# Keys, values, folding and mixing product moved from the first stage into the first edge pass, on half a ring of gathered rows; look-ups the other way

## The diff under test

The first stage keeps the norm, the product with `W_neigh` and the choice of the 32 largest; it stores the turned tiles (`t_xnT`) instead of `t_xn`. The constants for later stages and the zeroing of the sum table are issued in its loop, and the look-ups are made there, one pair of tiles behind. Keys, values and `dots` are made in the first half of the first edge pass, one tile for each 16 chunks; the fold comes in the middle; the product with `w_mix`, added to `x` and `bout`, is made in the second half and stored as `t_r1`, which the third stage reads. Inverse roots for this go from GpSimd to ScalarE and VectorE. The first pass gathers into 24 slots instead of 48, to leave room for the weights; row indices are written one group of eight chunks ahead instead of two.

```diff
+RING1 = 24
+LAPS = RING // RING1
+TRIO = 3
+NA = -(-NT // TRIO)
+assert LAPS * RING1 == RING and 2 * NA == NI and NA * TRIO == NT + 1
...
-        xn_T = view(reg, 0, KD, P2)
...
-        psZ = [psA[0], psA[1], psB[0], psB[1]]
+        psZ = [psA[0], psA[1], psB[0][:, 0:512], psB[0][:, 512:1024]]
...
+            def tables(g):
+
+                if g == 0:
+                    sp.wait_ge(lk, 1)
+                    sp.dma_start(tc[:, :, 0:P], c_dst).then_inc(lk_st, 16)
+                    sp.wait_ge(lk, 3)
...
+                if 4 <= g < 4 + len(loads) // 2:
+                    for dst_ap, src_ap in loads[2 * (g - 4):2 * (g - 4) + 2]:
+                        bring(dst_ap, src_ap, loaded)
+                if 14 <= g < 19:
+                    at = MORE + (g - 14) * ZPART * P
+                    sp.dma_start(t_sum[at:at + ZPART * P, :].rearrange("(r p) c -> p r c", p=P),
+                                 zrow[:, :].unsqueeze(1).to_broadcast([P, ZPART, D1])).then_inc(zeroed, 16)
...
+            for g in range(NG):
+                store_turned(g)
+                if g < NG - 1:
+                    load(g + 1)
+                tables(g)
+                if g > 0:
...
-                    sp.dma_start(nbuf(s, 0, D), a["x"][tile_rows(t), :]).then_inc(ld[s], 16)
-                    sp.dma_start(nbuf(s, 256, D), t_xn[tile_rows(t), :]).then_inc(ld[s], 16)
+                    sp.dma_start(nbuf(s, 0, D), t_r1[tile_rows(t), :]).then_inc(ld[s], 16)
...
-                for s in range(2):
-                    need(po, "P1", "sq_red", 2 * g + s + 1)
-
-                    nc.gpsimd.tensor_tensor(nbuf(s, 4160, 8), nbuf(s, 4144, 8), half[:, 0:8],
-                                            ALU.pow).then_inc(sg["rstd_kv"], 1)
+                else:
...
+                look_up(g)
...
-            def gather_pass(table_, i0):
+            def gather_pass(table_, i0, ring):
 
                 def body(it):
                     for h in range(GPI):
                         po.wait_ge(idx_ok, i0 + it * GPI + h + 1)
                         po.nop(nofuse=True)
                         for k in range(8):
+                            slot = (h * 8 + k) % ring
                             nc.gpsimd.indirect_dma_start(
-                                out=GR[:, h * 8 + k, 0:D], out_offset=None, in_=table_[:, :],
+                                out=GR[:, slot, 0:D], out_offset=None, in_=table_[:, :],
                                 in_offset=bass.IndirectOffsetOnAxis(ap=sidx[:, h, k:k + 1], axis=0)
-                            ).then_inc(g_sem[h * 4 + k // 2], 16)
+                            ).then_inc(g_sem[slot // TRIO], 16)
                 plain_groups(po, NI, body)
 
 
-            po.wait_ge(ones_ok, 1)
-            gather_pass(t_hs, 0)
+            po.wait_ge(ring_ok, 1)
...
+            gather_pass(t_hs, 0, RING1)
...
-                    need(pe, "P1", "ev_b", t)
-                    for n in range(2):
-                        for k in range(KD):
-                            last = mm(psB[0][:, n * 512:(n + 1) * 512], nbuf(s, 512 + k * P, P),
-                                      s_wkv[:, k, n * 512:(n + 1) * 512], start=(k == 0), stop=(k == KD - 1))
...
-            def mix_tokens(p):
-                for s in range(2):
-                    landed(pe, "P3", s, p)
-                need(pe, "P3", "xT_sb", 2 * p)
-                pe.nop(nofuse=True)
-                flip_wide(psA[0], 256).then_inc(sg["xT_ps"], 2)
-                need(pe, "P3", "xT_sb", 2 * p + 2)
-                need(pe, "P3", "var_ok", 2 * p)
-                for s in range(2):
-                    for k in range(KD):
-                        last = mm(psA[1][:, s * D:(s + 1) * D], xn_T[:, k, s * P:(s + 1) * P], w_mix[:, k, :],
-                                  start=(k == 0), stop=(k == KD - 1))
-                last.then_inc(sg["mm_a"], 2)
...
+            def keys_values(t, j, n, it):
+
+                if n == 0:
+                    pe.wait_ge(xT_in[j], 16 * it + 16)
+                    need(pe, "GA", "ev_b", t)
+                for k in range(KD):
+                    last = mm(psB[1][:, n * 512:(n + 1) * 512], side_xT[j][:, k * P:(k + 1) * P],
+                              s_wkv[:, k, n * 512:(n + 1) * 512], start=(k == 0), stop=(k == KD - 1))
+                if n == 1:
+                    last.then_inc(sg["mm_b"], 1)
+
+            def dot_products(t):
+                need(pe, "GA", "v_ok", t + 1)
+                need(pe, "GA", "dots_ok", t)
+                for p in range(PAIRS):
+                    last = mm(psT[1][:, p * P:(p + 1) * P], side_v[:, p * P:(p + 1) * P],
+                              side_kv[:, p * P:(p + 1) * P], start=True, stop=True)
+                last.then_inc(sg["dots_ps"], 1)
+
...
+            def mix_product(t, j, landed_):
+                pe.wait_ge(xT_in[j], landed_)
+                need(pe, "GB", "res_ok", t)
+                for k in range(KD):
+                    last = mm(psT[1][:, 0:D], side_xT[j][:, k * P:(k + 1) * P], w_mix[:, k, :],
+                              start=(k == 0), stop=(k == KD - 1))
+                last.then_inc(sg["mm_a"], 1)
...
+            def keys(it, cc):
+
+                h, j, t = cc // 8, cc // 16, TRIO * it + cc // 16
+                if h % 2 == 0 and cc % 8 in (1, 3):
+                    keys_values(t, j, cc % 8 // 2, it)
+                if h % 2 == 0 and cc % 8 == 5:
+                    dot_products(t - 1)
...
+            def body(it, beside):
                 for cc in range(RING):
                     c = it * RING + cc
                     if cc % 8 == 0:
                         pe.wait_ge(sel_ok, it * GPI + cc // 8 + 1)
-                    if cc % 2 == 0:
-                        pe.wait_ge(g_sem[cc // 2], it * 32 + 32)
+                    if cc % TRIO == 0:
+                        pe.wait_ge(g_sem[cc % RING1 // TRIO], 48 * LAPS * it + 48 * (cc // RING1) + 48)
                     if not (isinstance(c, int) and c < 4):
                         pe.wait_ge(sum_sb, c - 3)
-                    sum_chunk(psZ[cc % 4], cc % B, cc).then_inc(sum_ps, 1)
-            plain_groups(pe, NI, body)
+                    sum_chunk(psZ[cc % 4], cc % B, cc % RING1).then_inc(sum_ps, 1)
...
+            def keys_values(t):
+                need(act, "GA", "mm_b", t + 1)
+                need(act, "GA", "dots_ps", t)
+                need(act, "GA", "sq_red", t)
+                cp(side_kv, psB[1][:, :])
+                fn(side_sq, psB[1][:, :], ACT.Square).then_inc(sg["ev_b"], 1)
+
+            def root(t):
+                need(act, "GA", "sq_red", t + 1)
+                need(act, "GA", "v_ok", t)
+                fn(side_root, side_prod, ACT.Sqrt).then_inc(sg["rstd_kv"], 1)
+
+            def keys(it, cc):
+                t = TRIO * it + cc // 16
+                if cc % 16 == 6:
+                    keys_values(t)
+                if cc % 16 == 11:
+                    root(t)
...
+            def look_up(p):
+
+                v.wait_ge(lk_in, 32 * p + 32)
+                if not isinstance(p, int):
+                    v.nop(nofuse=True)
+                tiles = bass.ds(2 * p, 2)
+                for s in range(2):
+                    near(stt(match[:, s, :], found[:, s, 1:P], nid[:, 0, bass.ds(2 * p + s, 1)],
+                             found[:, s, P + 1:2 * P], ALU.is_equal, ALU.mult), True)
+                link(nc.vector.tensor_copy(look[:, 3, tiles], found[:, :, P]))
+                link(red(look[:, 2, tiles], match, AX.X, ALU.max))
+                tt(look[:, 5, tiles], found[:, :, 0], nid[:, 0, tiles], ALU.is_equal).then_inc(lk_ok, 1)
+                v.wait_ge(lk_ok, 2 * p + 2)
+
+            def chunks_of(p):
+
+                v.wait_ge(act_step, 2 * p + 2)
+                link(ts(lookf[:, :], look[:, 1, bass.ds(2 * p, 2)], C - 2.0, 0.0, ALU.add, ALU.max))
...
+                for r in range(TOPK_ROUNDS):
+                    for s in range(2):
+                        near(nc.vector.max(m8[s], h[s] if r == 0 else wk[s]), True)
+                    for s in range(2):
+                        near(nc.vector.match_replace(wk[s], m8[s], h[s] if r == 0 else wk[s], NEG), True)
+                    if r == 0 and not last_pair:
+                        tokens(g + 1)
+                for s in range(2):
+                    second(s)
+                    stored(v, "P1", "b", s, g)
+                    stt(nbuf(s, 1280, D), wk[s], NEG, h[s], ALU.is_equal, ALU.mult).then_inc(sg["hs_ok"], 1)
+                if not (isinstance(g, int) and g == 0):
+                    look_up(g - 1)
+                chunks_of(g)
...
+            def squares(t):
+                need(v, "GA", "ev_b", t + 1)
+                link(red(side_var, heads(side_sq), AX.X, ALU.add))
+                link(ts(side_var, side_var, 1.0 / L0_DH, LN_EPS, ALU.mult, ALU.add))
+                need(v, "GA", "rstd_kv", t)
```

(220 more changed lines are left out.)

589 lines of the change are left out of this document (265 added, 324 removed).

## The computation

```python
xn = _layernorm(x, axis=-1)
# graph term: the 32 largest of each row, summed over the edges of a target, by its degree
h_self, h_neigh = xn @ W_self, xn @ W_neigh
summed = segment_sum(_maxk(h_neigh, 32)[src], dst)
gnn = h_self + summed / maximum(deg, 1)
# linear attention, 8 heads of 64
q, k, v = split(xn @ Wqkv.T)                  # k, v normalised over each head's 64
dots = einsum('bhnd,bhne->bhde', k, v)        # over all nodes
mix = (einsum('bhnd,bhde->bhne', q, dots) / n) @ Wout.T + bout
x = x + gnn + mix
```

## Baseline

| what | value |
|---|---|
| time, median of 3 runs | 7562.3 us (7558.89 to 7565.52) |
| the profiled execution: its own time, its span | 7570.35 us, 7568.6 us |
| TensorE, VectorE, ScalarE, GpSimd busy, share of the span | 78%, 43%, 36%, 53% |
| chain of work that ended last: largest line | GpSimd, gather L900, 43% |
| first stage, 200 to 300 us: TensorE, VectorE, GpSimd busy | 66.70, 69.11, 22.12 us of 100 |
| first edge pass, 1200 to 1600 us: TensorE, VectorE, GpSimd busy; granted clock | 270.88, 51.03, 305.19 us of 400; 0.66 |
| third stage, 3000 to 3200 us: TensorE busy; granted clock | 190.59 us of 200; 1.00 |

### Its profile

One profiled execution on the slowest core, in us unless ns is written; L12 is line 12 of the kernel. 1 busy time (PEld: TensorE's weight loads), 2 busy tenths in 40 slices (PEclk: granted clock), 3 DMA queues, 4 the chain that ended last, 5 costly groups with the idle time before them and its releaser, 6 DMA issues.

```text
span 7568.6 us, 109786 instructions
## 1 busy us (share of the span) xinstructions
PE 5889.0 (78%) x22739; PEld 4224.1 (56%) x22739; DVE 3271.2 (43%) x10930; ACT 2741.3 (36%) x7060; POOL 3996.2 (53%) x4302
## 2 busy tenths in 40 slices
PE   4663666676676666986588888888888679999999
PEld 2442334344443435864366666666666468888888
DVE  5764111111111113448665556555555444444443
ACT  2331222222222222221145555545554424444443
POOL 1223777777777772324277777777777321111110
PEclk7886666666666667998699999999999889999999
DMA  3112444444444443324344444444445320001000
GB/s 90 37 34 86 107 116 115 116 116 116 116 116 116 117 115 91 106 81 161 115 122 122 123 122 123 122 122 122 122 123 123 78 77 24 23 23 29 24 23 11
DMA packets 446190, 705.27 MB, mean 93 GB/s; under 512 B 112470, under 2 KB 328782, under 8 KB 444841
## 3 DMA queue, kind: packets, MB, share of 16 engines
q0 software_dynamic: 171232, 467.42, 23.1%
q1 hardware_dynamic: 274506, 233.95, 12.6%
HBM read 567.02 MB, written 134.08 MB: 93 GB/s over the span
## 4 chain that ended last, share of the span: by engine, by line
POOL 43%; PE 28%; issue 16%; DVE 8%; DMA 2%; ACT 1%; SPq 1%; DVEq 1%; POOLq 0%; ACTq 0%
POOL reg L900 43%; PE psB L1480 9%; PE psA L1519 5%; PE psB L1223 2%; PE psT L1234 2%; PE psB L1116 1%; PE psB L1434 1%; PE psT L1444 1%; DVE nb L1955 1%; PE psB L1106 1%; DVE nb L1954 1%; DVE nb L1960 1%; PE psA L1207 1%; PE psA L1100 1%; PE psB L1055 0%
## 5 line engine op out<-in xcount | busy, mean ns | idle before, releaser
L900 POOL DMA_INDIRECT reg<-t_xn,sidx x1632 | 1702.2, 1043 | 589.1 <-issue 497.0
L1125 PE MATMUL psB<-reg 128*128 128x257 f32 x4896 | 1694.9, 448 | 390.2 <-DMA reg<-t_hs,sidx 353.5
L900 POOL DMA_INDIRECT reg<-t_hs,sidx x1632 | 1593.1, 976 | 510.1 <-issue 496.9
L1125 PEld LDWEIGHTS psB<-reg 128*128 128x128 f32 x4896 | 964.7, 216 | 812.1 <-ACT reg L1614 436.6
L2048 DVE TENSOR_TENSOR reg<-riota,slot_c 128x1024 f32<-128x1024 f32 x408 | 498.7, 1222 | 1809.6 <-PE psB L1125 1809.6
L1332 PE MATMUL psA<-reg,fold 128*128 128x257 f32 x3264 | 1064.5, 408 | 223.9 <-DVE nb L2309 205.3
L2309 DVE SCALAR_TENSOR_TENSOR nb<-psA,reg 128x257 f32<-128x257 f32 x1632 | 652.3, 421 | 852.4 <-DMA reg<-t_xn,sidx 662.8
L1125 PE MATMUL psA<-reg 128*128 128x257 f32 x1632 | 760.4, 616 | 298.0 <-DVE reg L2048 168.6
L1705 ACT COPY reg<-psB 128x257 f32<-128x257 f32 x1630 | 606.3, 372 | 930.0 <-PE psB L1125 905.6
L1332 PEld LDWEIGHTS psA<-reg,fold 128*128 128x128 f32 x3264 | 549.6, 189 | 585.4 <-DVE nb L2309 515.7
L848 POOL TENSOR_TENSOR nb<-nb,half 128x1 f32<-128x1 f32 x350 | 188.1, 551 | 1211.3 <-DVE nb L1834 1188.1
(11 more groups left out here) (435 smaller groups left out, 6598.9 us busy)
## 6 DMA issues: line engine op xcount, KB each, us to landing
t_sum<-reg SPq DMA_DIRECT2D x408, 128.5 KB
reg<-t_qk SPq DMA_DIRECT2D x1632, 16.1 KB
reg<-t_hs,sidx POOLq DMA_INDIRECT x1632, 2.8
reg<-t_xn,sidx POOLq DMA_INDIRECT x1632, 3.5
nb<-in_x SPq DMA_DIRECT2D x100, 128.0 KB, 2.5
t_xn<-nb SPq DMA_DIRECT2D x100, 128.0 KB, 1.7
nb<-t_xn SPq DMA_DIRECT2D x100, 128.0 KB, 2.9
t_sum<-zrow SPq DMA_DIRECT2D x1, 6425.0 KB
```

The source lines that it names most:

```text
L900: nc.gpsimd.indirect_dma_start(out=GR[:, h * 8 + k, 0:D], out_offset=None, in_=table_[:, :], in_offset=bass.IndirectOffsetOnAxis(ap=sidx[: ...
L1125: return mm(psums[:, 0:D1], SEL[:, s, :], GR[:, ring_slot, :], start=True, stop=True)
```

## Forecast, written ahead of the run

VectorE's in-order stream was taken to bind the first stage, GpSimd's gathers the first edge pass, TensorE the third stage. The sum was 7562 - 365 + 30 - 60, about 7170 us, range 7060 to 7290.

## Timing with the edit

New time over old: 0.9359, so faster.

The kernel after takes 7077.8 us (median of four runs, 7070.92 to 7080.07) against 7560.6 us before, measured beside it: a ratio of 0.9359 (95% interval 0.9343 to 0.9375), or 483 us less. The profiled executions spanned 7568.6 and 7078.3 us, 490.3 us apart.

The account below looks back on a forecast made before the run.

Parts of the forecast that it names:

- 365 were forecast: Up to the first gather: gathers begin near 405 us instead of 770, minus 365 us.
- VectorE and the others wait for loads at the start and for look-ups behind the first stage: Around the first stage: nearly idle until about 95 us, look-ups hold from 660 to 770; new start near 35.
- What stays in the first stage is 12 us a pair: First stage, bound by VectorE's in-order stream: 14 us a pair with look-ups, 350 us for 25 pairs instead of 555.
- The half ring of 24 slots is enough: First edge pass: 24 slots are still three groups, a group takes 10 us to gather, so the half ring suffices.
- The first pass loses 30 us: First edge pass, bound by GpSimd: 30 us allowed for TensorE near the gathers' pace, extra VectorE work, a slow start.
- The third stage loses 60 us of products: Third stage, bound by TensorE: mixing product 35.9 of 320 us and turning 10.8 go, about minus 60 us overall.
- The prediction's way to a slower kernel: First pass: TensorE stalls reach gathers, plus 320 us; first stage shrinks by 150 only; near 7680 us; slower: chance 0.04.

## Looking back

### Why the prediction had the mechanism, and fell 92 us short of the gain

The main cause of the outcome is that the first stage lost its longest chain: products of keys and values, their squares, roots, and the running product, which passed from TensorE to ScalarE, VectorE, GpSimd, VectorE, TensorE and VectorE again for each pair of tiles. With this chain alone left out of the kernel before, the kernel took 7315.8 us instead of 7557.4, and the stage's searches 287.8 us instead of 541.3. In the first edge pass, which is paced by GpSimd's gathers, the same work found room: the pass became only 46.2 us longer (2135.2 us from the first to the last gather, against 2089.0).

The predicted time was 7170 us, the measured one 7077.8 us. In the profiled executions the gain up to the first gather was 442 us where 365 were forecast. Of these 77 us more, 67 come from the new order of the search for the 32 largest values, which the forecast left out. The third stage gave 9 us more than forecast and the second edge pass 27, while the first pass lost 16 us more. Point by point:

- *VectorE and the others wait for loads at the start and for look-ups behind the first stage, and the change fills both.* Right. The stage began 75 us earlier (60 forecast), and the gathers came 13 us behind the last search instead of 125. Before, VectorE also worked on tables and constants from 32 to 79 us, ahead of the stage; part of this work now runs beside the gathers.
- *What stays in the first stage is 12 us a pair, the look-ups add perhaps 2, so 14 us a pair and 350 us in all.* This is the step that failed. The 12 us were right (287.8 us without the chain), and the look-ups, with what else came into the loop, added some 2.6 us a pair. But the estimate took over the old pace of the search for the 32 largest, though the diff has it work on both tiles by turns, and a round then takes 1.45 us for two tiles instead of twice 1.12. With the searches one after the other, the rest of the change as it was, the stage took 353.7 us, the 350 of the estimate, and the kernel 7147.0 us; with turns 286.9 us and 7077.8. This term of about 67 us was missing from the sum.
- *The half ring of 24 slots is enough.* Right: the kernel before with 24 slots instead of 48, and nothing else changed but the indices written one group ahead, took 7555.1 us, ratio 0.9998 (0.9988 to 1.0007).
- *The first pass loses 30 us, to TensorE near the gathers' pace, VectorE's extra work beside GpSimd, and a slow start.* The size was near (46.2 us) by luck, since the reasons were wrong. TensorE was granted a clock of 0.85 beside the keys, up from 0.66, and was busy 352 of 500 us, no nearer to its limit. The moved VectorE work hardly slows a gather: 47 that began during its reduction took 0.949 us, a plain gather's time. Nearly all the loss is in gathers that begin while VectorE builds the 0/1 matrix which multiplies the gathered rows; they end some 0.8 us behind that instruction. They were held 0.25 us on average before (1.193 against 0.946) and 0.51 us in the first half of the pass after, since the matrix now comes at another moment between two gathers; what moved it was not tried apart. With one of the instruction's inputs read from PSUM in the second half of the pass, and one copy to put it there, the mean gather there fell from 1.003 to 0.948 us and the kernel to 7037.5 us.
- *The third stage loses 60 us of products.* 69 us went between the last gather of the first pass and the first of the second, 9 more than forecast. No run changed this stage alone; in the trace the mixing product and one of the two turnings are gone, and TensorE is still busy 303 of 320 us (2600 to 2920 us), against 306 of 320 before.
- The second pass, on which the prediction was silent, became 27 us shorter. Its mean gather fell from 1043 to 1026 ns, and 1632 times 17 ns are 28 us. The same matrix instruction stands there: the gathers that met it took 1.752 us on average before (175 of them, between 4000 and 5900 us) and 1.604 us after (176, between 3500 and 5400 us). What shifted the meeting there was not tried.

The prediction's way to a slower kernel was that TensorE, at the clock of 0.66, takes longer for 16 chunks with their keys than the gathers do, and that the half ring passes each such stall on to them. It did not happen: beside the added products the granted clock was higher, 0.85.

### What to carry to other kernels

A stage whose engines hand each tile around spends much of its time in the hand-overs, so count the waits in front of a moved operation with its busy time: here 78 of the 172 us that VectorE spent on the moved operations, over 18 pairs of tiles, were waits. When a diff moves work, also read what it does to the work that stays; a search that alternates between two independent tiles gave 67 us that no moved operation accounts for. And where one engine paces a stage by many short instructions, look at their longest ones, not at their mean: which instruction of another engine was under way when a long one began told the cause.

### What the runs showed of the hardware

- A gather of GpSimd (0.95 us) that begins while VectorE builds the 0/1 matrix from two inputs in SBUF (1.22 us) ends some 0.8 us behind that operation, so it takes up to 2 us; one that began earlier is not touched. With one input of the matrix operation read from PSUM, 87 gathers met it and none was held; in the same run an addition of 128x256 with two inputs in SBUF held 5 of 11 gathers, up to 1.18 us. In the kernel after a reduction, with one input, held none of 47. The Trainium skill, "SBUF — State Buffer", section "Who interferes with whom", says that a VectorE instruction with two SBUF inputs contends with a GpSimd instruction that reads SBUF, that they contend for an exclusive lock, and that the order of issue decides which of the two blocks. The traces agree where VectorE came first (1.95 us against 0.95). The other way round they show no blocking: of 176 matrix operations of the kernel before (1000 to 2800 us) 169 began while a gather ran, and all took 1.22 or 1.23 us.
- Two large inputs are not the only case. In the kernel after, a gather met an operation on one tile and a column of factors, both in SBUF, and took 1.52 us; it was the only gather to meet it.

```profile
336.26 1.13 DVE L2168 TENSOR_SCALAR ewb<-ewb,cols 128x1632 f32<-128x1632 f32 x1
...
336.68 1.52 POOL L970 DMA_INDIRECT reg<-t_hs,sidx  x1 [0.30 <-issue]
```

- TensorE's granted clock in the first pass rose from 0.66 to 0.85 when the keys' products were put between the sums (first half of the pass). So 16 chunks with their keys took hardly more of TensorE's time than 16 chunks alone had: 70% busy (351.96 of 500 us) against 68% (270.88 of 400 us).
